# Local attention: TensorE's value products 0 and 1 of a tile side by side, with the next tile's key and query transposes behind both

### What is the reference?

```python
q = l2norm(q) * qs
k = l2norm(k) * ksc
q, k = rotary_xpos(q, k)
...
bk, bv = (look_around(bk), look_around(bv))      # window before + own window: 256 keys
sim = jnp.einsum('bhwid,bhwjd->bhwij', bq, bk)
sim = jnp.where(mask, -jnp.finfo(sim.dtype).max, sim)
attn = jax.nn.softmax(sim, axis=-1)
out = jnp.einsum('bhwij,bhwjd->bhwid', attn, bv)
```

### What was edited?

Per tile, TensorE's order around the value products of packs 0 and 1 becomes: values of t+1, transposed input of t+3, weigh pack 0, weigh pack 1, transposes of the next keys, transposes of the next queries, keys of t+2. Before it was: values, weigh 0, input, transposes of keys, weigh 1, transposes of queries, keys. No instruction is added or taken away, no buffer is changed, and the orders of the other engines stay.

```diff
@@ -1534,13 +1534,12 @@
                     transpose_probs(t, 1, more)
                     if more:
                         make_values(t + 1, 1 - p)
-                    weigh(t, 0)
                     if more == 3:
                         make_later_input(t + 3, 1 - p, not begins)
+                    weigh(t, 0)
+                    weigh(t, 1)
                     if more:
                         transpose_keys(t + 1)
-                    weigh(t, 1)
-                    if more:
                         transpose_queries(t + 1)
                     if more >= 2:
                         make_keys(t + 2, p, more - 1)
```

### What did one profiled run look like?

How to read it: one execution, slowest core, us unless ns; L and a number is a source line. 1 busy time by engine, 2 the same in 40 slices (tenths; PEclk the granted TensorE clock), 3 DMA queues, 4 the chain that set the end, 5 groups by cost and what they waited for, 6 DMA issues and landing times. The chain is left out here.

```text
span 2725.8 us, 44774 instructions
## 1 busy us (share of the span) xinstructions
PE 2517.6 (92%) x13944; PEld 1529.0 (56%) x13944; DVE 2166.0 (79%) x4533; ACT 1591.9 (58%) x3493; POOL 570.3 (21%) x411
## 2 busy tenths in 40 slices
PE   6777999999999999997999999799989999997998
PEld 3333333333333333345777777588767777775777
DVE  5888999999999999977888888465558788884665
ACT  3543676666666666654666666444346666664342
POOL 2211011101110101026333333100033333331000
PEclk8786999999999999998999999899989999998999
DMA  3344354555445445464000000220020000001121
GB/s 131 118 126 134 99 128 116 139 133 130 113 110 129 118 117 131 112 198 120 18 15 21 15 17 18 80 70 22 1 63 10 8 10 8 10 16 43 46 68 40
DMA packets 124230, 204.42 MB, mean 75 GB/s; under 512 B 22225, under 2 KB 71441, under 8 KB 120769
## 3 DMA queue, kind: packets, MB, share of 16 engines
q1 hardware_dynamic: 111344, 169.86, 22.5%
q0 software_dynamic: 8688, 21.27, 2.8%
q10 hardware_dynamic: 4080, 11.86, 1.2%
HBM read 124.91 MB, written 54.13 MB: 66 GB/s over the span
## 5 line engine op out<-in xcount | busy, mean ns | idle before, releaser
L1101 ACT ACTIVATE probs<-st_ps 128x512 f32<-128x512 f32 (+3 forms) x640 | 339.4, 530 | 306.7 <-PE st_ps L1030 166.3
L1154 DVE SCALAR_TENSOR_TENSOR geo_x<-geo_rows,kp_t 128x512 f32<-128x512 f32 (+3 forms) x640 | 439.8, 711 | 3.8 <-ACT probs L1103 3.7
L1133 DVE TENSOR_REDUCE chunk_max<-a_ps 128x1 f32<-128x512 f32 (+3 forms) x640 | 359.2, 603 | 42.3 <-PE a_ps L1013 36.8
L1103 ACT ACTIVATE probs<-geo_x 128x512 f32<-128x512 f32 (+3 forms) x640 | 360.8, 564 | 12.8 <-DVE geo_x L1160 12.4
L1441 PE MATMUL local_in_ps<-w_local,local_ht 128*128 128x512 f32 x1152 | 323.1, 418 | 10.1 <-ACT local_sq L1583 5.7
L1602 ACT ACTIVATE local_probs<-local_s_ps,local_bias,local_inv 128x256 f32<-128x256 f32 x512 | 283.0, 564 | 15.5 <-DVE local_bias L1700 15.5
L1045 PE MATMUL o_ps<-probs,vx_first 128*33 128x512 f32 (+3 forms) x1280 | 275.0, 552 | 0.0
L1609 ACT ACTIVATE local_pt<-local_pt_ps 128x512 f32<-128x512 f32 x256 | 152.4, 596 | 209.0 <-PE local_pt_ps L1499 201.7
L1045 PE MATMUL o_ps<-probs,vx_ 128*33 128x512 f32 (+3 forms) x1280 | 273.9, 550 | 0.0
L1899 PE MATMUL ff_ag_ps<-ff_ht_parts,w 128*128 128x512 f32 (+1 forms) x1056 | 257.9, 403 | 17.1 <-DVE ff_gate L2008 9.0
L1696 DVE TENSOR_REDUCE local_top<-local_s_ps 128x4 f32<-128x1024 f32 x128 | 156.8, 1225 | 119.7 <-PE local_s_ps L1485 119.7
(11 more groups left out here) (199 smaller groups left out, 4151.8 us busy)
## 6 DMA issues: line engine op xcount, KB each, us to landing
geo_rows<-geo SPq DMA_DIRECT2D x64, 512.0 KB, 7.6
piece_lo<-in_pieces POOLq DMA_DIRECT2D x15, 768.0 KB, 6.0
weight_parts<-piece_hi SPq DMA_DIRECT2D x15, 768.0 KB, 3.4
weight_parts<-piece_lo SPq DMA_DIRECT2D x15, 768.0 KB, 6.0
raw<-out_t SPq DMA_DIRECT2D x128, 64.0 KB
shares_in<-shares SPq DMA_DIRECT2D x64, 128.0 KB, 4.9
q_first<-q_parts SPq DMA_DIRECT2D x24, 256.0 KB, 4.0
k_first<-k_parts SPq DMA_DIRECT2D x24, 256.0 KB, 6.2
```

The lines of the kernel that those rows point to most:

```text
L1101: act.activation(probs[:, s % PSLOTS, 0, off:GTOK], st_ps[:, (b * NB + s) % STBANKS, off:GTOK], ACT.Exp).then_inc(q["st_used"], 1)
L1103: act.activation(probs[:, s % PSLOTS, 1, off:GTOK], geo_x[:, s % GSLOTS, off:GTOK], ACT.Exp).then_inc(q["probs_ready"], 1)
L1133: dve.reduce_max(chunk_max[:, it, c:c + 1], a_ps[:, n % ABANKS, 0:width], AX.X).then_inc(q["a_used"], 1)
L1154: ins = dve.scalar_tensor_tensor(out[:, off:GTOK], geo[:, 1, at], kp_t[:, j, ds(b, 1)].rearrange("p o -> p o"), geo[:, 0, at], ALU.add, AL ...
```

### How fast was the old version?

| what | value |
|---|---|
| median of three | 2723.16 us (2721.64 to 2728.06) |
| span of the profiled execution | 2725.8 us |
| TensorE matmul busy | 2517.6 us, 92% |
| VectorE busy | 2166.0 us, 79% |
| ScalarE busy | 1591.9 us, 58% |
| GpSimd busy | 570.3 us, 21% |
| one tile of local attention, steady state | 14.90 us (weigh of pack 0 at 2047.15 and again at 2062.05) |
| granted TensorE clock, 2040 to 2470 us | 1.00 |

### Faster or slower?

The edit saved 0.74% of the run time.

The changed kernel takes 2704.56 us (median of four, 2695.03 to 2706.4) where the kernel before took 2724.74 us beside it (four runs, 2721.64 to 2728.06): a ratio of 0.9926, 95% interval 0.9907 to 0.9945. It is about 20 us faster.

A forecast was written before the change was run, and what follows sets the result against it. The prediction took TensorE's wait for VectorE's pack-3 normalisation as the bound; ending that 0.12 to 0.2 us earlier over 62 tiles saves 7 to 12 us, giving 2713 us, between 2698 and 2723.

The forecast's parts named there:

- the wait that sets the tile: Local attention, steady state: TensorE waits once a tile, 0.30 us before the transposes of pack 3, for VectorE's normalisation.
- far end: VectorE's first pack-3 normalisation instruction gets through undisturbed: TensorE's whole wait and its saving go, about 0.4 us a tile, 26 us.
- saved TensorE work ahead of it gains nothing by itself: TensorE before pack 3's transposes: shorter work gains nothing; only bringing the normalisation forward shortens the tile.
- The normalisation takes 1.71 us because it runs into GpSimd's sum: VectorE, pack 3: normalisation takes 1.71 us because GpSimd's sum, 1.29 us long, starts 0.01 us behind it.
- Weigh 1 will be held by ScalarE's copy: TensorE: weigh 1 is held by ScalarE's copy of pack 1, done at 2062.90, starting about 2062.96 instead of 2063.45.
- the query transposes and with them GpSimd's sum come 0.12 us earlier: TensorE's query transposes end near 2064.58 instead of 2064.70; GpSimd's sum waits for them and moves by the same 0.12 us.
- The forecast's terms: For the query transposes' end: weigh 1's start 2062.96, its 0.42 us, a gap of 0.17, about 0.8 for both transposes.
- the one return that was counted: TensorE: one return from value products to full-width work removed; a return or entry costs 0.17 to 0.36 us of issue.
- ScalarE loses its wait of 0.22 us: ScalarE: input before weigh 0 removes its 0.22 us wait; pack 3's exponentials and normalisation start up to 0.22 us earlier.
- The end of the normalisation follows GpSimd's mostly: VectorE, pack 3: normalisation ends 0.12 to 0.2 us earlier a tile; over 62 tiles, 7 to 12 us.
- the two cases: Normalisation's end following GpSimd's, 7 to 12 us gained, or VectorE's first instruction getting through undisturbed, 26 us.
- Slower, if the key transposes behind weigh 1 hold up ScalarE: Held weigh 1 delays key transposes some 0.6 us, ScalarE's copies and next tile; 0.1 us a tile, 2729 us; slower: chance 0.07.

### Why was the prediction right?

The forecast was 2713 us, between 2698 and 2723, with faster by over 0.3% the likeliest; 2704.56 us was measured, 0.74% faster. The direction was right, and so was the wait that sets the tile. The size was too small, 7 to 12 us forecast and 20 measured, since the end of the normalisation came forward by a way that the forecast had kept for its far end.

**The main cause.** The transposed input of tile t+3 now stands ahead of the first value products (weigh 0), so ScalarE no longer waits for it, and VectorE starts the softmax normalisation of the tile's last pack, pack 3, 0.34 us earlier in the tile. The first of its two instructions is then through before GpSimd's sum of the next queries begins. Before, that instruction met the sum and took 1.45 us instead of 0.35; now the second one does. The normalisation ends 0.32 us earlier in every tile, and TensorE, which waited 0.30 us a tile for it, hardly waits: the tile is 14.66 us instead of 14.99. Moving the input alone took the kernel from 2719.89 to 2694.51 us; moving the second value products (weigh 1) ahead of both sets of transposes, with the input left behind weigh 0, gave 2719.75 us, nothing. With GpSimd's sum held until the normalisation was done, and TensorE's order untouched, the kernel before dropped from 2719.89 to 2695.77 us, ratio 0.9903: the collision is what the kernel paid for.

**Forecast: TensorE waits for one thing in each tile, the normalisation of pack 3, and saved TensorE work ahead of it gains nothing by itself.** The wait is the right one: with the sum held back it was gone and the tile 0.38 us shorter, and with weigh 1 moved alone it stayed whole, 8.4 us over 26 tiles. That saved TensorE work gains nothing by itself was not tested alone, since no run saves such work and leaves all else. But it agrees with the changed kernel: its tile became 0.33 us shorter, as much as the end of the normalisation came forward (0.32).

**Forecast: The normalisation takes 1.71 us because it runs into GpSimd's sum.** Right, and shown by the run with the sum held back: 0.62 us once the two were apart. In every trace the price goes to the one that comes second, or to VectorE at a tie: VectorE's instruction takes 1.45 us when it starts 0.01 us ahead of the sum; when it starts 0.08 us ahead, it takes 0.35 and the sum 1.42 instead of 1.29. The Trainium skill says this in "SBUF — State Buffer", section "Who interferes with whom": "Issue order, not op shape, decides who blocks." The trace agrees, except that at a lead of 0.01 us by the records VectorE still was the one that took longer.

**Forecast: Weigh 1 will be held by ScalarE's copy; the query transposes and with them GpSimd's sum come 0.12 us earlier.** Right in kind: weigh 1 waits 0.26 us. The sum came 0.07 us earlier. The forecast's terms do not add up as written: weigh 1 from 2062.96, its 0.42, a gap of 0.17 and about 0.8 for the transposes make 2064.35 and not 2064.58; the rest is the stretch by which the matmuls' modelled end lies behind their loads, which it did not name. In the changed kernel both sets of transposes take 1.09 us to that end, 0.86 of it loads. The change also saves more than the one return that was counted: over 27 tiles the list of waits has 54 entries into value products instead of 80, and 27 returns fewer, and the hold on weigh 1 takes part of that back.

**Forecast: ScalarE loses its wait of 0.22 us, so the normalisation starts up to 0.22 us earlier.** Mis-sized: 0.34. The idle time in the row counts from the end of one ScalarE instruction to the start of the next, but consecutive ones overlap by about 0.12 us (a copy of 0.59 us from 2033.23, the next start at 2033.70). A wait removed gives back the idle time and the overlap.

**Forecast: The end of the normalisation follows GpSimd's mostly, 0.12 to 0.2 us earlier.** This is the step that failed in size: 0.32. The end does follow the sum's, but by 0.41 us before and 0.16 us after, since the first of the two instructions has moved from behind the sum to ahead of it; that gives 0.25 us, and the earlier sum the other 0.07. The forecast named that case, the first instruction let through, and priced it at 26 us as the far end (the whole wait and the saving ahead of it, 0.4 us a tile). It was the actual one, short of that price because the second instruction still collides: with the sum held back in the changed kernel too, the tile is another 0.13 us shorter. That the measured time lies between the two cases owes something to the width of the range.

**Missing from the sum: the turn of the loop.** Every second tile the program's loop turns. When TensorE's last transposes of a tile are held back, a gap of some 0.25 us shows before the next tile's mask products, 0.11 us a tile on average. In that case the loop's branch on TensorE's queue ends only some 0.1 us ahead of the end of the transposes' loads; where nothing holds them back it ends 0.65 us or more ahead, and there is no gap. This goes far to explain that removing the collision in the kernel before gained 0.38 us a tile rather than 0.30. The changed kernel still has the gap: with the sum held back as well, its tile fell from 14.66 to 14.53 us. No run changed the loop alone, so its share is read from the rows.

**Forecast: Slower, if the key transposes behind weigh 1 hold up ScalarE.** Did not happen. ScalarE's copy of the keys comes after its last exponentials of the tile and found the transposes done: it starts 4.60 us after the transposes of pack 0, against 4.86 before.

**What joining the value products is worth.** Free of the collision, the changed order makes a tile 0.08 us shorter than the order before (14.53 against 14.61 us). In the changed kernel it costs: it brings the query transposes, and so GpSimd's sum, 0.07 us forward, onto VectorE's second instruction. The input alone ran tiles of 14.61 us, where GpSimd's sum and not VectorE is the one that takes longer; the whole change ran tiles of 14.66. On one chip they took 2697.55 and 2704.69 us; those intervals overlap, and of that difference the tiles explain 3 us (0.05 us over 62 tiles). Of the 7.6 us between the two profiled spans, 3.2 lie ahead of the first copy of the output, where the two kernels do nearly the same work. Why they differ there stays open.

### What carries over to other kernels?

When two engines collide in every turn of a loop, look at the single instructions and at the order of their starts, not at the summed row: here a start 0.07 us earlier decided whether VectorE paid 1.1 us or GpSimd 0.13. Before pricing a reordering of TensorE, find the wait that ends last in a turn and follow back what releases it; here that led to ScalarE's wait for a small transpose, not to the work that was regrouped. Where such a collision sets the pace, a wait that keeps the less urgent engine away is worth a trial: one such wait gave the kernel before as much as the best reordering (2695.77 against 2694.51 us).

### What did the runs show of the hardware?

- A VectorE tensor_scalar of 128x256 f32 takes 0.35 us alone and 1.45 us when a GpSimd tensor_tensor of 128x512 f32 (1.29 us) starts at the same moment. When VectorE's starts 0.06 to 0.08 us ahead it still takes 0.35 us, and GpSimd's takes 1.42. When VectorE's was recorded only 0.005 to 0.015 us ahead, it was VectorE that took longer, in each of some 58 tiles of the kernel before and of the changed kernel.
- GpSimd's power function on 128x16 (2.91 us) runs beside the same VectorE instruction and does not stretch it, as this stretch of the kernel before shows (timeline); a pair that starts 0.04 us ahead of the power function takes 0.67 us:

```profile
2042.10 0.67 DVE L1707 TENSOR_SCALAR local_probs<-local_probs,local_rden 128x256 f32<-128x256 f32 x2
...
2042.14 2.91 POOL L1781 TENSOR_TENSOR local_inv<-local_norm,half 128x16 f32<-128x16 f32 x1 [2.79 <-DVE local_norm L1685]
...
2043.12 0.62 DVE L1707 TENSOR_SCALAR local_probs<-local_probs,local_rden 128x256 f32<-128x256 f32 x2
```

- Going between value products (64 columns) and full-width work costs TensorE 0.17 us of issue each way, and 0.36 us when the value products follow directly on the 512-column products of the values. The Trainium skill has it in "TensorEngine Tiling (Array Packing)", section "Key Properties", that changing the tiling mode drains TensorE. The gaps in these rows stand where 128*64 and 128*128 products meet, which agrees; no run here shows what happens inside them.
- A turn of the program's loop has a branch of 0.21 us on TensorE's queue. It cost TensorE a gap of some 0.25 us where a wait had held back the matmuls ahead of it, in 12 of the 13 turns of a layer, and none where nothing held them.
